# Negated scale in the query, and early reciprocals spread by GpSimd, in an eight-head attention

## The edit

The query is multiplied by the negated scale when it leaves PSUM, and its bias likewise (once, in the preparation). The scores then come out negated and scaled. VectorE takes their minimum and writes it straight into the exponential's bias, where it took the maximum, drained, and multiplied by the negated scale; the exponential's own scale becomes -1. The reciprocal of the row sums moves in VectorE's step from near the end to just ahead of the two reductions, into a tile with two buffers, and waits there for the exponentials of the block before. The copy that spreads it over the features moves to GpSimd, behind the row's addition of the context bias and ahead of the layer norm factors; TensorE's transpose waits for that copy.

```diff
--- before.py
+++ after.py
@@ -270,7 +270,7 @@
         d_s, d_neg, d_exp, d_pt, d_pts = (sem(f"d_{n}") for n in ("s", "neg", "exp", "pt", "pts"))
         d_t3, d_ts, d_wl = sem("d_t3"), sem("d_ts"), sem("d_wl")
         dw_in, d_prep_pe, d_prep_dve = sem("dw_in"), sem("d_prep_pe"), sem("d_prep_dve")
-        d_based, d_prep_pool = sem("d_based"), sem("d_prep_pool")
+        d_based, d_prep_pool, d_spread = sem("d_based"), sem("d_prep_pool"), sem("d_spread")
 
         e_dve, e_pe, e_act = sem("e_dve"), sem("e_pe"), sem("e_act")
         empty_ready, emptied, scattered = sem("empty_ready"), sem("emptied"), sem("scattered")
@@ -382,7 +382,7 @@
         rsc, mrp, vc = piece(4), piece(4), piece(4)
         rsum2 = piece(2 * HEADS).rearrange("p (a h) -> p a h", a=2)
         sta, stc = (piece(24).rearrange("p (b k) -> p b k", k=6) for _ in range(2))
-        router_sum, router_ctx, rinv1 = piece(MOE_E), piece(MOE_E), piece(HEADS)
+        router_sum, router_ctx, rinv1, bq_neg = piece(MOE_E), piece(MOE_E), piece(2 * HEADS).rearrange("p (a h) -> p a h", a=2), piece(1)
 
         used[0] = 1024 + nb
         probs, first, cmp = room(nb, MOE_E), room(nb, MOE_E), room(nb, MOE_E)
@@ -648,6 +648,11 @@
                     pool.tensor_tensor(scaled[:, par % 2], n2[:, par % 2], ratio[:, at(j + 2)].broadcast_to([P, P]), ALU.mult)
                     pool.drain()
                     pool.tensor_tensor(named[:, at(j + 2), 0:P], scaled[:, par % 2].unsqueeze(1), ctx_bias.unsqueeze(1), ALU.add).then_inc(d_based, 1)
+                if on(j - 1):
+                    wait(pool, d_rinv, j, own=True)
+                    wait(pool, d_t3, j + 2)
+                    pool.tensor_copy(rinv2[:, (par + 1) % 2].rearrange("p (h n) -> p h n", n=DK),
+                                     rinv1[:, (par + 1) % 2].unsqueeze(2).broadcast_to([P, HEADS, DK])).then_inc(d_spread, 1)
                 if par == 3 and on(j - 4):
                     b = at(j - 7, 4)
                     wait(pool, d_mv3, j - 3, own=True)
@@ -1241,6 +1246,7 @@
                 dve.tensor_scalar(w, w, scale, None, ALU.mult)
             dve.drain()
             dve.tensor_copy(bv_all, bv_col.broadcast_to([P, P]))
+            dve.tensor_scalar(bq_neg, bq_col, -DK ** -0.5, None, ALU.mult)
             dve.drain().then_inc(d_prep_dve, 1)
             dve.wait_ge(d_prep_pe, 2)
             dve.tensor_tensor(ctx_bias, D[:, 64:64 + P], bo, ALU.add)
@@ -1259,10 +1265,8 @@
                 def largest(h):
                     m = slice(4 * h, 4 * h + 4)
                     wait(dve, d_s, 2 * j + h + 1)
-                    dve.tensor_reduce(mx[:, m], heads4(C[h]), X, ALU.max)
-                    dve.drain()
                     wait(dve, d_exp, 2 * j + h - 1)
-                    dve.tensor_scalar(negm[:, m], mx[:, m], -DK ** -0.5, None, ALU.mult).then_inc(d_neg, 1)
+                    dve.tensor_reduce(negm[:, m], heads4(C[h]), X, ALU.min).then_inc(d_neg, 1)
 
                 if on(j + 1):
                     wait(dve, d_s, 2 * j)
@@ -1271,6 +1275,10 @@
                                              const("head_in_half").unsqueeze(2).broadcast_to([P, 4, P]), ALU.add, ALU.mult)
                     dve.tensor_copy(direct[:, at(j + 1), :], A[1][:, 3 * P:3 * P + MOE_E].unsqueeze(1))
                     dve.drain().then_inc(d_km, 1)
+                if on(j - 1):
+                    wait(dve, d_exp, 2 * j)
+                    wait(dve, d_spread, j - 2)
+                    dve.reciprocal(rinv1[:, (par + 1) % 2], rsum2[:, (par + 1) % 2]).then_inc(d_rinv, 1)
                 if on(j):
                     largest(0)
                     largest(1)
@@ -1295,13 +1303,6 @@
                     k = par % 4
                     wait(dve, d_rs1, j + 8 - k, own=True)
                     stats(sta[:, k], mva[:, k], H[:, at(j + 8), :]).then_inc(d_mv1, 1)
-                if on(j - 1):
-                    wait(dve, d_exp, 2 * j)
-                    wait(dve, d_t3, j + 2)
-                    dve.reciprocal(rinv1, rsum2[:, (par + 1) % 2])
-                    dve.drain()
-                    dve.tensor_copy(rinv2[:, (par + 1) % 2].rearrange("p (h n) -> p h n", n=DK),
-                                    rinv1.unsqueeze(2).broadcast_to([P, HEADS, DK])).then_inc(d_rinv, 1)
                 if on(j - 2):
                     wait(dve, d_pv, j - 1)
                     wait(dve, d_ts, j + 3)
@@ -1459,7 +1460,7 @@
                     for k in range(4):
                         c = 4 * h + k
                         last = act.activation(prob2[:, par % 2, c, :], C[h][:, k * P:k * P + P], ACT.Exp, bias=negm[:, c:c + 1],
-                                              scale=DK ** -0.5, accum_out=rsum2[:, par % 2, c:c + 1])
+                                              scale=-1.0, accum_out=rsum2[:, par % 2, c:c + 1])
                     last.then_inc(d_exp, 1)
 
                 if on(j - 2):
@@ -1471,7 +1472,7 @@
                     wait(act, d_s, 2 * j)
                     wait(act, d_pv, j - 2)
                     wait(act, d_km, j + 2)
-                    act.activation(qT[:, (par + 1) % 2], A[1][:, 0:P], ACT.Identity, bias=bq_col)
+                    act.activation(qT[:, (par + 1) % 2], A[1][:, 0:P], ACT.Identity, bias=bq_neg, scale=-DK ** -0.5)
                     for o in range(2):
                         act.activation(vals[:, (par + 1) % 4, o::2, o * DK:o * DK + DK],
                                        A[1][:, 2 * P:3 * P].rearrange("p (h o n) -> p h o n", o=2, n=DK)[:, :, o, :], ACT.Copy)
@@ -1738,7 +1739,7 @@
                         wait(pe, d_n2, j + 3)
                         last = pe.transpose(A[0][:, 0:P], n2[:, par % 2], ident)
                     if on(j - 2):
-                        wait(pe, d_rinv, j - 1)
+                        wait(pe, d_spread, j - 1)
                         last = pe.transpose(A[0][:, P:2 * P], rinv2[:, par % 2], ident)
                     last.then_inc(d_t3, 1)
                 if on(j):
```

## The computation

```python
def _layernorm(x, g, b):
    mu = x.mean(-1, keepdims=True)
    var = ((x - mu) ** 2).mean(-1, keepdims=True)
    return (x - mu) * jax.lax.rsqrt(var + LN_EPS) * g + b
...
B, S, D = x.shape                       # 64, 128, 128
dk = D // N_HEADS                       # 128 // 8
h = _layernorm(x, ln1_g, ln1_b)
q = (h @ wq + bq).reshape(B, S, N_HEADS, dk)
k = (h @ wk + bk).reshape(B, S, N_HEADS, dk)
v = (h @ wv + bv).reshape(B, S, N_HEADS, dk)
scores = jnp.einsum('bqhd,bkhd->bhqk', q, k) / np.sqrt(dk).astype(np.float32)
attn = jax.nn.softmax(scores, axis=-1)
ctx = jnp.einsum('bhqk,bkhd->bqhd', attn, v).reshape(B, S, D)
x = x + ctx @ wo + bo
h2 = _layernorm(x, ln2_g, ln2_b)
moe_out = _moe(h2.reshape(-1, D), router_w, router_b, w1, b1, w2, b2)
return x + moe_out.reshape(B, S, D)
...
h = _L0_tok_ref(x, ...)
h = h + _L0_attn_ref(_layernorm(h, axis=-1), ...)
h = h + _L0_ffn_ref(_layernorm(h, axis=-1), ...)
h = h + _L1_attn_ref(_layernorm(h, axis=-1), ...)
h = h + _L1_ffn_ref(_layernorm(h, axis=-1), ...)
return h
```

## Where the time went without the edit

| what | before |
|---|---|
| time, median of 2 runs | 1981.53 us |
| time of the profiled execution | 1984.27 us |
| its span | 1982.5 us |
| busy in the whole span: TensorE, VectorE, ScalarE, GpSimd | 81%, 67%, 59%, 47% |
| busy in 1240 to 1640 us (400 us of the attention): TensorE, VectorE, ScalarE, GpSimd | 291.84, 270.87, 289.09, 181.93 us |
| mean granted TensorE clock there, share of full speed | 0.88 |

### Profiler output for the unedited kernel

One profiled execution on the slowest core, in us unless ns is written; L12 is line 12 of the kernel. 1 busy time (PEld: TensorE's weight loads), 2 busy tenths in 40 slices (PEclk: granted clock), 3 DMA queues, 4 the chain that ended last, 5 costly groups with the idle time before them and its releaser, 6 DMA issues.

```text
span 1982.5 us, 43215 instructions
## 1 busy us (share of the span) xinstructions
PE 1604.9 (81%) x10623; PEld 1330.3 (67%) x10624; DVE 1327.6 (67%) x3869; ACT 1162.0 (59%) x3810; POOL 922.2 (47%) x1645
## 2 busy tenths in 40 slices
PE   4999999999999489999999687767776782308887
PEld 2999999999999267777777464545554561307776
DVE  6888888888887857777777565666666675204553
ACT  1666666666666257777777523767666682104554
POOL 2555555555554334444444402344444442574555
PEclk7999999999999589999999887888888896559999
DMA  6000000000000900000000000000000003003330
GB/s 195 1 0 0 0 0 0 0 0 0 0 0 1 150 12 1 0 0 0 0 0 0 6 0 1 7 11 11 11 8 8 11 12 96 32 30 48 48 46 17
DMA packets 53841, 37.90 MB, mean 19 GB/s; under 512 B 10496, under 2 KB 49564, under 8 KB 53556
## 3 DMA queue, kind: packets, MB, share of 16 engines
q1 hardware_dynamic: 41508, 30.99, 6.7%
q0 software_dynamic: 12272, 6.22, 2.3%
HBM read 22.00 MB, written 17.86 MB: 20 GB/s over the span
## 4 chain that ended last, share of the span: by engine, by line
PE 50%; DVE 17%; issue 12%; DVEq 7%; ACT 4%; POOLq 4%; POOL 3%; DMA 1%; SPq 1%; ACTq 0%
PE bank L287 19%; PE bank L1555 6%; PE bank L1579 6%; PE bank L1547 6%; PE bank L1750 4%; DVE small L1262 3%; PE bank L1587 3%; DVE parts L1153 3%; ACT bank L1401 2%; POOL sorted_x L696 2%; DVEq L1324 2%; POOLq L682 1%; DVEq L1329 1%; DVE arena L1137 1%; DVE small L1055 1%
## 5 line engine op out<-in xcount | busy, mean ns | idle before, releaser
L287 PE MATMUL bank<-parts 128*128 128x512 f32 x2304 | 597.9, 405 | 15.7 <-DVE parts L1153 4.3
L287 PEld LDWEIGHTS bank<-parts 128*128 128x128 f32 x2304 | 416.9, 190 | 141.7 <-DVE parts L1153 61.2
L621 POOL TENSOR_TENSOR parts<-arena,parts 128x512 fp32r<-128x512 f32 x128 | 164.6, 1286 | 224.0 <-ACT parts L1394 224.0
L1401 ACT ACTIVATE bank<-bank,vecT 128x512 f32<-128x512 f32 x256 | 169.5, 662 | 109.2 <-PE bank L287 106.9
L1362 ACT ACTIVATE arena<-bank,small 128x128 f32<-128x128 f32 x512 | 179.9, 377 | 81.2 <-DVE small L1072 81.2
L1461 ACT ACTIVATE arena<-bank,small 128x128 f32<-128x128 f32 x512 | 179.7, 377 | 25.9 <-DVE small L1265 25.7
L708 POOL DMA_INDIRECT out<-arena x71 | 110.3, 1554 | 83.0 <-DVE arena L1340 78.9
L1164 DVE TENSOR_TENSOR bank<-bank,arena 128x512 f32<-128x512 f32 x128 | 89.3, 698 | 83.7 <-ACT bank L1401 83.6
L1369 ACT ACTIVATE arena<-bank 128x512 f32<-128x512 f32 x128 | 76.4, 597 | 113.1 <-PE bank L287 108.3
L1514 ACT ACTIVATE arena<-bank,arena 128x128 f32<-128x128 f32 x284 | 81.0, 369 | 85.5 <-PE bank L1807 85.5
L1579 PEld LDWEIGHTS bank<-arena 128*128 128x128 f32 x1024 | 124.2, 192 | 4.9
(11 more groups left out here) (369 smaller groups left out, 3672.2 us busy)
## 6 DMA issues: line engine op xcount, KB each, us to landing
sorted_x<-empty SPq DMA_DIRECT2D x1, 4579.5 KB, 35.6
arena<-sorted_x SPq DMA_DIRECT2D x71, 64.5 KB, 1.8
out<-big SPq DMA_DIRECT2D x16, 256.0 KB, 2.3
wide<-ids_rows SPq DMA_DIRECT2D x3, 896.0 KB, 10.8
big<-in_L_ffn_w SPq DMA_DIRECT2D x1, 2048.0 KB, 9.2
con<-in_constants SPq DMA_DIRECT2D x1, 1681.5 KB, 7.1
out<-arena POOLq DMA_INDIRECT x71
sorted_x<-wide,arena POOLq DMA_INDIRECT x64, 2.3
```

The costliest lines, as they stand in the source:

```text
L287: last = eng.matmul(dst, lhs[a], rhs[b], start=start and k == 0, stop=stop and k == 2)
L621: pool.tensor_tensor(hid_lo[:, c % 4], hid[:, (c // 2) % 2], hid_hi[:, c % 4].bitcast(F32), ALU.subtract).then_inc(lo_even, 1)
L1401: act.activation(ring[c % 4][:], ring[c % 4][:], ACT.Gelu, bias=fb1[:, c:c + 1]).then_inc(gelu_done, 1)
```

## Expected

VectorE's program order was taken to bound the attention, with ScalarE the limit of a plain step after the change. Four steps falling from 27.9 to 23.3 us, some 14 times, gave 64 us less: 1918 us, range 1892 to 1952.

## Timing with the edit

The kernel now needs 3.1% less time.

The changed kernel takes 1920.43 us (median of 2 runs, 1919.23 to 1921.63) where the kernel before takes 1981.53 us. The ratio is 0.9692, with a 95% interval of 0.965 to 0.9733: 61 us less. Measured again on another occasion it took 1920.64 us beside 1985.24 us, a ratio of 0.9673 (0.9652 to 0.9694).

What follows compares the result with a forecast made beforehand.

Steps and rivals of the forecast that it cites:

- main mechanism: Attention: VectorE's program order sets the pace; shortening it and releasing the scores before its step ends saves 64 us.
- The multiplications: Attention, VectorE: the small multiplication behind each of two reductions goes, saving about 0.25 us twice per step.
- VectorE would have slack, and ScalarE would limit a plain step to 5.2 us: Plain attention step: ScalarE, 4.88 us busy plus some gaps, becomes the limit, 5.2 us in place of 5.93.
- The step with the wait for GpSimd's factors: Every fourth attention step, 10.08 us: the 3.0 us wait stays, the 1.59 us scores wait goes, about 2.4 us less.
- Four steps: Attention, groups of four steps: from 27.9 to 23.3 us each, 64 us over some 14 groups.
- The way to the other side: Attention: early reciprocals' wait and GpSimd's later factors tie engines into a ring, 0.3 us longer in 64 steps, 2000 us.
- The copy on GpSimd: Attention: spreading copy leaves VectorE and the reciprocal fills the former wait, 0.42 us less between it and the context product.

## Looking back

### Why the prediction was right

The forecast was 1918 us, from 1892 to 1952; measured were 1920.43 and 1920.64 us. The total held, with the main mechanism right and one statement wrong. That it came within 3 us is in part luck: three short steps of 5.2 us were forecast, 15.6 us together; in most groups they took 4.68, 5.92 and 5.09 us, 15.7 us together, for reasons that the forecast did not have.

**The main cause.** In the attention VectorE's own order of work set the pace: the two reductions with a multiplication and drains behind each, the layer norm work, the reciprocals and their spreading copy, and then a wait for the next scores, which TensorE starts only behind the transpose of that copy. The change shortens this string in two places, and either is worth 47 us alone: with the minimum alone the kernel took 1938.3 us and with the early reciprocals spread by GpSimd alone 1939.0 us, beside 1985.7 us. Together they give 61 to 65 us. In the second, most of the gain seems to be not less work but an earlier release of the scores: with early reciprocals VectorE's wait for the scores fell from 42.7 us to 2.3. With VectorE's work untouched and only TensorE's scores issued ahead of the transposes it fell to 2.7, and the kernel took 1954.1 us, 32 us less. That this 32 is the same part of the second half's 47 is argued from the equal waits, not measured by itself.

**The multiplications, forecast at 0.25 us twice.** Mis-sized, too low. That was read from the start of one reduction to the start of the next, 0.94 us against 0.69, and doubled. The pair with its multiplications and drains took 2.03 us to the next work and takes 1.21 us: 0.8 us. With the minimum alone a plain step fell by 0.7 us, from 5.96 to 5.27. The sum left out what stands behind the second reduction.

**VectorE would have slack, and ScalarE would limit a plain step to 5.2 us.** This step failed. A plain step is 4.67 us on VectorE, from context product to context product. With the multiplications put back into the changed kernel it grew to 5.33 us, so it pays 0.66 of the 0.8 us and VectorE has next to no slack; in the trace it shows only gaps of 0.2 us. ScalarE is full as well in the same stretch, but its step takes 4.88 us and not 5.2. Before, that step was 4.88 us of work and three gaps: 0.61 us for VectorE's masked keys, 0.24 us, and 0.23 us for the bias. The first and the last have gone, and the work beside them now overlaps a little, so 4.64 us of busy time and one gap of 0.24 us are left. ScalarE falls 0.2 us behind VectorE per plain step and catches up in its wait of 2.9 us, once in four steps.

**The step with the wait for GpSimd's factors, every fourth, forecast from 10.08 us to about 7.7.** It is 7.79 us, measured from reduction to reduction. The 3.0 us wait for GpSimd's layer norm factors stays, as was said: 38.9 us before and 38.8 us after, over 13 times. The 1.59 us wait for the scores behind it is gone.

**Four steps, forecast from 27.9 us to 23.3, 14 times.** They take 22.6 to 22.9 us in three early groups and 23.8 to 23.9 us in nine later ones, 23.59 us on average. Twelve such groups gave 50.9 us and the steps before and behind them 8.5 us, 59.4 us in all between the first and the last context product. Two things eat what the short steps give back. First, GpSimd's copy and its wait for the reciprocals come ahead of its other layer norm factors, and VectorE waits 0.68 us for those once a group. That step takes 5.15 and 5.18 us with either half of the change alone, where this wait is hardly there, and 5.09 us with both; with the copy early on VectorE the wait was gone and the step took 4.79 us. Second, TensorE has half its clock behind the long wait, and in nine groups so long that VectorE waits 0.53 us for the keys' matmuls and 0.78 us for the next scores, and the step is 5.92 us, not 4.67. With five matmuls in that wait, whose result nothing reads, the mean granted clock of the attention rose from 0.90 to 0.99, that step was 4.67 us in all 12 groups, and the kernel took 1916.1 us (a ratio of 0.9654, 0.9638 to 0.967, which overlaps the change's; the step lengths show the gain, not the total).

These two are about two thirds of the reason why 47 and 47 do not make 94: in the traces, from the first to the last context product, the two halves alone save 22.8 us more, added up, than the whole change, of which 8.9 lie in the step with the wait for the other factors and 6.8 in the one behind the half clock. What makes up the rest was not tested.

The Trainium skill, in "TensorE: Matmul & The Clock Gate", Part 1, says that the engine's clock has two levels, 1.2 and 2.4 GHz, set by how busy it has been, and that the moment of the change varies with a watch that runs free of the program. The traces agree: the granted clock is 0.50 or 1.00 over whole microseconds, and after the same pause of 1.9 us the half clock lasts 3.4 us in one group and 6.8 us in another.

**The way to the other side,** a ring in which the reciprocals' early wait for the exponentials and GpSimd's late factors make each step 0.3 us longer, did not form. VectorE's wait for ScalarE ahead of the reciprocals came to 4.0 us in all, and GpSimd's part is the 0.68 us above.

**The copy on GpSimd,** counted in the forecast as part of 0.42 us saved per step, saves nothing of its own. With reciprocals and copy both early on VectorE the kernel took 1914.4 us, a ratio of 0.9639 (0.9622 to 0.9655) against 0.9673 (0.9652 to 0.9694) for the change: 0.12 us more in a plain step, 0.3 us less in the step with GpSimd's wait. In the traces these even out, and the lead comes from the 5.8 us step, which TensorE's half clock made in five groups there and in nine in the change. So what counts is that the copy is early. GpSimd's copy at the old, late place was not tried.

### What to carry to other kernels

Where engines run in fixed order, look at what an engine's last product of a step gates on another engine: issuing it half a step earlier, or issuing the gated work first, gains without less work (here 32 us from order alone). Measure the price of small operations by the distance over the whole stretch, drains included, and not between two starts inside it. Two cuts in one string do not add up where another chain then ends last (here GpSimd's factors, or TensorE at half clock), so look for the next limit in each step, and for the clock of an engine that idles just ahead of it.

### What the runs showed that was not expected

A pause of 1.9 us between TensorE's matmuls, once in about 23 us, was followed by 3.4 or 6.8 us at half clock in all 11 groups that had it, although TensorE had matmuls in flight all the time afterwards. Only the 6.8 us cost time: with 3.4 us the step was 4.67 us as well. The 6.8 us came nine groups in a row; why was not tested. The first two groups have pauses of 0.8 and 1.1 us and kept the full clock, but in a second trace of the same kernel the 0.8 us pause was followed by 3.4 us at half clock too. Useless matmuls in the gap gave back 1.25 us in each of nine groups and took about 1.15 us in two, where the half clock came elsewhere; at the end, where there is no long wait, they cost 5.1 us. A matmul of 128x256 in float32 was recorded as two instructions, and 16 of them took 7.17 us at full clock, 0.45 us each.
